# Gated delta rule and expert FFN on eight cores: levels 0 and 1 of the score tree from one product, a bank moved, f in fp32r parts

**Profiler page.** One profiled execution on the slowest core, in us unless ns is written; L12 is line 12 of the kernel. 1 busy time (PEld: TensorE's weight loads), 2 busy tenths in 40 slices (PEclk: granted clock), 3 DMA queues, 4 the chain that ended last, 5 costly groups with the idle time before them and its releaser, 6 DMA issues.

```text
span 649.0 us, 25701 instructions; the slowest of 8 cores (633.8 to 649.0 us)
## 1 busy us (share of the span) xinstructions
PE 563.3 (87%) x10712; PEld 460.2 (71%) x10712; DVE 468.1 (72%) x1117; ACT 401.1 (62%) x943; POOL 265.8 (41%) x351
## 2 busy tenths in 40 slices
PE   1758889898999998989898989899988989889996
PEld 1646767676777876767776766678776778778885
DVE  4568686868697768786876968677687964686676
ACT  2567476767686757576767575757576655354452
POOL 6243543535354434343444544344253324223441
PEclk9868598979899899889798989897879998889999
DMA  8011010101010101010101010101000001111430
GB/s 232 29 34 35 4 36 2 36 3 36 2 38 3 37 2 37 3 36 3 36 3 37 2 36 3 36 3 36 3 4 2 4 6 49 36 62 54 126 97 33
DMA packets 8882, 20.65 MB, mean 32 GB/s; under 512 B 1088, under 2 KB 4416, under 8 KB 8768
## 3 DMA queue, kind: packets, MB, share of 16 engines
q1 hardware_dynamic: 8768, 19.01, 9.7%
HBM read 17.96 MB, written 1.05 MB: 29 GB/s over the span
## 4 chain that ended last, share of the span: by engine, by line
PE 57%; ACT 15%; DVE 13%; issue 11%; POOL 1%; DMA 1%; POOLq 0%; DVEq 0%; ACTq 0%
PE bank L1598 8%; PE bank L1451 7%; PE bank L1452 6%; PE bank L1453 6%; PE bank L1760 5%; PE bank L1700 4%; DVE kq L963 3%; PE bank L1675 3%; ACT junk L665 2%; PE bank L1731 2%; PE bank L1708 2%; ACT L479 2%; PE bank L1512 2%; PE bank L1716 2%; ACT kqr L555 2%
## 5 line engine op out<-in xcount | busy, mean ns | idle before, releaser
L336 POOL TENSOR_TENSOR kl<-kl,tot 128x256 f32<-128x256 f32 x96 | 65.0, 677 | 155.8 <-PE bank L1598 155.8
L1598 PE MATMUL bank<-kq,kl 128*32 128x32 f32 (+1 forms) x2304 | 82.3, 219 | 12.0 <-DVE kq L963 8.9
L1598 PEld LDWEIGHTS bank<-kq,kl 128*32 128x32 f32 (+1 forms) x2304 | 69.8, 131 | 26.2 <-issue 12.5
L963 DVE TENSOR_TENSOR kq<-kq,tot 128x512 f32<-128x512 f32 x96 | 84.7, 882 | 2.7 <-PE bank L1598 2.7
L1451 PE MATMUL bank<-xhi,whi 128*128 128x512 f32 x168 | 80.7, 480 | 3.1 <-DVE xall L1127 2.1
L1452 PE MATMUL bank<-xlo,whi 128*128 128x512 f32 x168 | 69.0, 411 | 0.0
L1453 PE MATMUL bank<-xhi,wlo 128*128 128x512 f32 x168 | 68.5, 408 | 0.0
L314 POOL TENSOR_TENSOR wlo<-wraw,whi 128x768 fp32r<-128x768 f32 x18 | 34.1, 1899 | 41.4 <-ACT whi L704 41.4
L1451 PEld LDWEIGHTS bank<-xhi,whi 128*128 128x128 f32 x168 | 33.5, 200 | 17.4 <-issue 10.5
L350 POOL TENSOR_TENSOR tot<-a 128x256 f32<-128x256 f32 x16 | 9.8, 613 | 77.2 <-ACT a L543 77.2
L1760 PE MATMUL bank<-wo_sb,ogT 128*128 128x256 f32 x128 | 35.9, 406 | 5.8 <-ACT ogT L672 5.8
(11 more groups left out here) (204 smaller groups left out, 1643.9 us busy)
## 6 DMA issues: line engine op xcount, KB each, us to landing
par<-params_dram SPq DMA_DIRECT2D x16, 519.0 KB, 3.7
wraw<-ffn_dram SPq DMA_DIRECT2D x18, 384.0 KB, 3.1
xall<-x_dram SPq DMA_DIRECT2D x2, 512.0 KB, 7.7
wo_sb<-wo_dram SPq DMA_DIRECT2D x1, 1024.0 KB, 10.6
out_dram<-xall SPq DMA_DIRECT2D x2, 512.0 KB, 2.9
wfa_sb<-wfa_dram SPq DMA_DIRECT2D x1, 128.0 KB, 3.6
wga_sb<-wga_dram SPq DMA_DIRECT2D x1, 128.0 KB, 3.3
wb_sb<-wb_dram SPq DMA_DIRECT2D x1, 8.0 KB, 3.1
```

Of the source, the lines that this page charges most:

```text
L336: pool.tensor_tensor(halves(kl[:, :], w)[:, :, 0, :], src, totr.broadcast_to([P, SEQ // (2 * w), w]), ALU.mult).then_inc(s["kl_ready"], 1)
L963: dve.tensor_tensor(view, view, totl.unsqueeze(1).broadcast_to([P, 2, m, w]), ALU.mult).then_inc(s["kq_ready"], 1)
L1598: ins = pe.matmul(dst, left[:, n * P + at:n * P + at + size], right[:, :, runs, :], start=True, stop=True)
```

**Timings so far.**

| what | value |
|---|---|
| time, median of 3 runs | 652.42 us (650.45 to 653.82) |
| the profiled execution's own time | 650.48 us |
| its span on the slowest core (core 2) | 649.0 us; cores 633.8 to 649.0 |
| mean granted TensorE clock of that core | 0.900 |
| TensorE busy | 563.3 us, 87% of the span |
| VectorE busy | 468.1 us, 72% |
| ScalarE busy | 401.1 us, 62% |
| GpSimd busy | 265.8 us, 41% |
| chain that ended last, by engine | TensorE 57%, ScalarE 15%, VectorE 13%, issue 11%, GpSimd 1% |

**Reference program.**

```python
def attn(x):                              # x: 16 x 512 x 256, 8 heads of 128
    q, k, v = (silu(conv4(x @ W.T)) for W in (Wq, Wk, Wv))
    q, k = scale**2 * rmsn(q), scale * rmsn(k)
    g = -exp(A_log) * softplus(x @ Wfa.T @ Wfb.T + dt_bias)     # decay per channel
    beta = sigmoid(x @ Wb.T)
    def step(S, q_t, k_t, v_t, g_t, b_t):                       # over 512 tokens
        S = S * exp(g_t)[..., None]
        S = S + k_t (outer) (b_t * (v_t - k_t @ S))
        return S, q_t @ S
    return (rmsn(o) * o_norm_w * sigmoid(x @ Wga.T @ Wgb.T)) @ Wo.T
x = x + attn(layernorm(x))
x = x + experts(layernorm(x))             # 8 routed (top 2) and 1 shared
```

**Modification.**

- `kq` gets a plain (undecayed) and a decayed part for k and for q. A ScalarE copy `odd_copy` puts the plain odd token pairs beside the decayed ones, and one product of level 1's shape with twice the columns gives levels 0 and 1 together. Level 0's own product and its `kq` update are gone; `kq_init` is two VectorE operations, the second with the decay of two tokens already multiplied in. `kl`'s first update no longer waits for a product.
- Level 5 goes from products of 128 x 128 tokens to blocks of 32 rows.
- Half of the output projection goes to bank 7 instead of bank 0, with other waits.
- The f product is made of three fp32r products in place of one float32 product; the split weights take 896 columns rather than 768.
- The order of the operations is another on every engine, and the first three heads have an order of their own instead of `step(0)` to `step(2)`.

```diff
-        kq = [sb(f"kq{p}", [P, 2 * SEQ]) for p in range(3)]
+        kq = [sb(f"kq{p}", [P, 4 * SEQ]) for p in range(3)]
 def out_banks(j):
-    return (bank[0], bank[1]) if j < LAST else (bank[6], bank[7])
+    return (bank[7], bank[1]) if j < LAST else (bank[7], bank[6])
 # GpSimd
 def parameters_low(j):
-    pool.tensor_tensor(wlo[j % 2][:, :], par[j % 2][:, QKV:FB], ...)
+    pool.tensor_tensor(wlo[j % 2][:, :], par[j % 2][:, QKV:GB], ...)
 def kl_update(j, l):
-    pool.wait_ge(s["lvl_mm"], LEVELS * j + l + 1)
     if l == 0:
...
+        pool.wait_ge(s["decay_done"], j + 1)
+        pool.tensor_tensor(every_other(kl[:, :], 0), every_other(kqr[j % 2][:, 0:SEQ], 0),
+                           every_other(a[j % 2][:, :], 1), ALU.mult).then_inc(s["kl_ready"], 1)
+        return
+    pool.wait_ge(s["lvl_mm"], PRODS * j + l)
 # ScalarE
+def odd_copy(j):
+    after(act, s["lvl_mm"], PRODS * (j - 3) + 1)
+    act.wait_ge(s["silu_done"], 3 * j + 2)
+    dst = kq[j % 3][:, :].rearrange("p (g z m f) -> p g z m f", g=2, z=2, f=4)[:, :, 0, :, 2:4]
+    src = kqr[j % 2][:, :].rearrange("p (g m a b) -> p g m a b", g=2, a=2, b=2)[:, :, :, :, 1]
+    act.activation(dst, src, ACT.Copy).then_inc(s["odd_ok"], 1)
 # VectorE
 def kq_init(j):
-    dve.tensor_tensor(kq[j % 3][:, :].rearrange("p (g c) -> p g c", g=2), ... a ..., ALU.mult)
+    dve.tensor_tensor(dst[:, :, :, :, 0], src[:, :, :, :, 0], ... a, even pairs ..., ALU.mult)
+    dve.wait_ge(s["tot_step"], (LEVELS - 1) * j + 1)
+    dve.tensor_tensor(dst[:, :, :, :, 1], src[:, :, :, :, 1], ... tot_view(j % 2, 1) ..., ALU.mult)
 # TensorE
 def project_f(j):
-    pe.matmul(b_q[:, :], par[j % 2][:, FB:FB + P], faT[j // HEADS][:, :], start=True, stop=True)
+    three_products(b_q[:, :], whi[j % 2][:, FB:FB + P], wlo[j % 2][:, FB:FB + P], fahiT[j // HEADS][:, :],
+                   faloT[j // HEADS][:, :], True, True)
 def level(j, l):
+    if l == 1:
+        right = kq[j % 3][:, :].rearrange("p (z m f) -> p z m f", z=4, f=4)[:, :, :, 2:4]
+        for n in range(NCH):
+            for at in range(0, P, QUAD):
+                fours = slice((n * P + at) // 4, (n * P + at + QUAD) // 4)
+                dst = to[at:at + QUAD, 0:2 * P].rearrange("p (z n c) -> p z n c", z=4, c=QHALF)[:, :, n, :]
+                ins = pe.matmul(dst, left[:, n * P + at:n * P + at + QUAD], right[:, :, fours, :], ...)
+        return
-    size = QUAD if l < LOW else P
-    cols = size // 2
+    size = QUAD if l <= LOW else P
+    cols = QHALF if l < LOW else size if l == LOW else HALF
-        for at in range(0, P, size):
+        for at in range(0, P, QUAD if l < LOW else HALF if l == LOW else P):
 def chunk_outputs(j, n):
-        after(pe, s["ogt_ev"], j)
+        after(pe, s["x2_add"], 2 * j - 1)
```

More of the change, by code:

```diff
@@ L26 @@
 LEVELS = 7
+PRODS = LEVELS - 1
 LOW = 5
@@ L131, in delta_moe @@
         xn = sb("xn", [P, NCH * HID])
-        faT = [sb(f"faT{b}", [P, SEQ]) for b in range(BATCH)]
+        fahiT = [sb(f"fahiT{b}", [P, SEQ], F32R) for b in range(BATCH)]
+        faloT = [sb(f"faloT{b}", [P, SEQ], F32R) for b in range(BATCH)]
         gaT = [sb(f"gaT{b}", [P, SEQ]) for b in range(BATCH)]
@@ L168, in delta_moe @@
         tot = [sb(f"tot{p}", [P, TOT_LEN]) for p in range(2)]
-        kq = [sb(f"kq{p}", [P, 2 * SEQ]) for p in range(3)]
+        kqr = [sb(f"kqr{p}", [P, 2 * SEQ]) for p in range(2)]
+        kq = [sb(f"kq{p}", [P, 4 * SEQ]) for p in range(3)]
         kl = sb("kl", [P, SEQ])
@@ L430, in _ @@
             pool.wait_ge(s["zero_ok"], 1)
-            for i in range(NHEAD):
+            totals(0, 1)
+            totals(0, 2)
+            totals(0, 3)
+            parameters_low(1)
+            batch_rstd(0)
+            softplus_low(1)
+            totals(0, 4)
+            totals(0, 5)
+            kl_update(0, 0)
+            totals(0, 6)
+            softplus_high(1)
+            kl_update(0, 1)
+            totals(0, 7)
+            parameters_low(2)
+            totals(1, 1)
+            kl_update(0, 2)
+            totals(1, 2)
+            kl_update(0, 3)
+            softplus_low(2)
+            totals(1, 3)
+            inverse_norms(0)
+            kl_update(0, 4)
+            kl_update(0, 5)
+            softplus_high(2)
+            stage_low_weights(1)
+            stage_low_weights(2)
+            totals(1, 4)
+            totals(1, 5)
+            kl_update(0, 6)
+            kl_update(1, 0)
+            totals(1, 6)
+            totals(1, 7)
+            batch_rstd(1)
+            totals(2, 1)
+            parameters_low(3)
+            kl_update(1, 1)
+            totals(2, 2)
+            kl_update(1, 2)
+            inverse_norms(1)
+            stage_low_weights(0)
+            totals(2, 3)
+            kl_update(1, 3)
+            kl_update(1, 4)
+            softplus_low(3)
+            softplus_high(3)
+            kl_update(1, 5)
+            for i in range(3, NHEAD):
                 step(i)
+            kl_update(LAST - 1, 6)
             kl_update(LAST, 0)
+            totals(LAST, 4)
+            totals(LAST, 5)
+            totals(LAST, 6)
             totals(LAST, 7)
             kl_update(LAST, 1)
+            inverse_norms(LAST)
+            weights_low(0)
             kl_update(LAST, 2)
@@ L767, in _ @@
             exp_table()
-            for i in range(NHEAD):
-                step(i)
+            parameters_high(1)
+            tap0(0, 0)
+            decay(0)
+            tap0(0, 1)
+            tap0(0, 2)
+            softplus_abs(1)
+            softplus_exp(1)
+            ln_table()
+            softplus_max(1)
+            softplus_ln(1)
+            silu_tanh_table()
+            silu(0, 0)
+            silu(0, 1)
+            tap0(1, 0)
+            gate(0)
+            k_copy(0)
+            odd_copy(0)
@@ new lines, in _ @@
+            silu(0, 2)
+            tap0(1, 1)
+            exp_table()
+            stage_evict(1)
+            parameters_high(2)
+            decay(1)
+            tap0(1, 2)
+            softplus_abs(2)
+            softplus_exp(2)
+            x_evict(0, 2)
+            ln_table()
+            stage_exp(0)
+            softplus_ln(2)
+            silu_tanh_table()
+            x_evict(0, 3)
+            silu(1, 0)
+            silu(1, 1)
+            silu(1, 2)
+            softplus_max(2)
@@ new lines, in _ @@
+            high_level_5(0)
+            x_evict(0, 4)
+            turned_v(0)
+            gate(1)
+            at_blocks(0)
+            t64_diagonal(0)
+            tap0(2, 0)
+            turned_k(0)
+            high_level_6(0)
+            exp_table()
+            x_evict(0, 5)
+            decay(2)
+            stage_exp(1)
+            parameters_high(3)
+            tap0(2, 1)
+            k_copy(1)
+            odd_copy(1)
+            t_evict(0, 5)
+            x_evict(0, 6)
+            t_evict(0, 6)
@@ new lines, in _ @@
+            tap0(2, 2)
+            w_evict(0, 0)
+            softplus_abs(3)
+            softplus_exp(3)
+            ln_table()
+            softplus_max(3)
+            softplus_ln(3)
+            exp_table()
+            x_evict(1, 2)
+            silu_tanh_table()
+            stage_evict(0)
+            for i in range(3, NHEAD):
+                step(i)
+            silu_tanh_table()
+            silu(LAST, 0)
+            weights_high(0)
+            x_evict(LAST - 1, 3)
+            silu(LAST, 1)
@@ L1308, in _ @@
             beta_scale(0)
-            for i in range(NHEAD):
+            conv(0, 0, 1)
+            stage_late(1)
+            conv(0, 0, 2)
+            conv(0, 0, 3)
+            stage_low(0)
+            conv(0, 1, 1)
+            conv(0, 1, 2)
+            conv(0, 1, 3)
+            softplus_one(1)
+            conv(0, 2, 1)
+            softplus_rest(1)
+            conv(0, 2, 2)
+            conv(0, 2, 3)
+            kq_init(0)
+            gram_diagonal(0)
+            gram_sums(0)
+            low_evict(0, 0)
@@ new lines, in _ @@
+            conv(1, 0, 1)
+            kq_update(0, 1)
+            low_evict(0, 1)
+            conv(1, 0, 2)
+            scales(0)
+            l_times_d(0)
+            conv(1, 0, 3)
+            conv(1, 1, 1)
+            conv(1, 1, 2)
+            kq_update(0, 2)
+            conv(1, 1, 3)
+            turn_ld(0)
+            conv(1, 2, 1)
+            one_more_square(0)
+            one_less_ld(0)
+            conv(1, 2, 2)
+            t_of_fours(0)
+            low_evict(0, 2)
+            t_turn(0, 1)
@@ new lines, in _ @@
+            softplus_one(2)
+            softplus_rest(2)
+            stage_late(0)
+            conv(1, 2, 3)
+            t_update(0, 2)
+            t_turn(0, 2)
+            kq_update(0, 3)
+            low_evict(0, 3)
+            t_update(0, 3)
+            low_evict(0, 4)
+            kq_update(0, 4)
+            kq_init(1)
+            t_turn(0, 3)
+            stage_low(1)
+            kq_update(0, 5)
+            gram_diagonal(1)
+            kq_update(0, 6)
+            t_update(0, 4)
```

(118 more changed lines are left out.)

470 lines of the change are left out of this document (235 added, 235 removed).

**Predicted.** The prediction took TensorE to bound the kernel, busy 28.7 of 32.5 us a head. From 652 us it took 20, from 14 to 19 us over 16 heads and 4 at the start: 632 us, range 614 to 648.

**Effect.** Run time went up by 2.9%.

The changed kernel takes 670.54 us (median of 4 runs, 669.24 to 673.68), the kernel before 651.52 us beside it: a ratio of 1.029, 95% interval 1.024 to 1.035. It is slower by 19 us.

The account below looks back on a forecast made before the run.

Parts of the forecast that it names:

- The work in a head: On TensorE, changes to levels 0, 1, 5 and the f product save 0.9 to 1.2 us a head, 14 to 19 in all.
- what leaves TensorE counts nearly in full: Steady heads: TensorE bounds, so its 0.9 to 1.2 us less a head becomes time saved, if other engines keep slack.
- A second step: First three heads: their new order gives a few us more, as TensorE is not full there; counted as 4 us.
- The other side that was named: Every head: ScalarE's added 0.9 us delays silus and evictions, about half a microsecond more each, 661 us; slower given 0.13.

**Why the prediction was wrong.**

The forecast was 632 us, by 16 heads of 0.9 to 1.2 us less on TensorE and 4 us from the new order of the first three heads; measured were 670.5 us, where the kernel before takes 651.5. Below, figures of the median core are medians of the 8 cores of one profiled execution; its span grew by 23.5 us, from 639.9 to 663.4. Work is TensorE's busy time counted as at 2.4 GHz, that is less four tenths of its busy time at 1.2 GHz, as the same matmuls took 1.67 to 1.69 times as long there.

**The work in a head was sized rightly.** From the output of head 4 to that of head 8 the median core has 104.0 us of work before and 100.2 after, 0.95 us a head less. By the products' own durations level 0's 0.46 us went, and the joint product of levels 0 and 1 takes 0.68; level 5 went from 1.16 to 0.64 us (forecast about 0.45), and f from 1.10 to 0.91. Over the whole kernel the work fell by 10.4 us, below the 14 to 19 of the forecast. VectorE's 0.5 us a head less and ScalarE's 0.66 more came as forecast; GpSimd's busy time grew by 0.67 us a head, where 0.3 were forecast.

**The step that failed: "what leaves TensorE counts nearly in full".** That TensorE is busy for 28.7 of a head's 32.5 us was read as a bound by its work. But part of that busy time is at 1.2 GHz, and TensorE waits in every head. In the same four heads, with 3.8 us less work, the time went only from 127.4 to 126.6 us: idle time grew by 0.8 us and busy time at 1.2 GHz from 25.4 to 33.3, of which four tenths are 3.2. A run that changes nothing else says the same: with level 5 alone in blocks, in the kernel before and in its order, the median core has 6.0 us less work and 28.2 us more at 1.2 GHz, and the kernel got no faster, 655.6 us for 651.5 (ratio 1.008, 1.003 to 1.012).

**A second step had the wrong sign: the new order was to give 4 us at the start, and stood at nothing elsewhere in the sum.** The new order at both ends is the main cause that the kernel became slower, and not only no faster.

- *Both ends, 12.7 of the 23.5 us; shown.* With the first three heads run by the step function and the operations behind the last step in their old order, and no other change, the median span fell from 663.4 to 650.7 us and the kernel from a ratio of 1.029 to 1.011. Each end gave its part alone as well in the profiles: 6.2 us at the start, 6.4 at the end. What in the two orders costs the time was not taken apart.
- *From the output of head 0 to that of head 12, 10.0 us; in part argued.* There the work fell by 10.4 us and the stretch grew from 378.2 to 388.2 us: 5.4 us more idle, and 36.3 us more busy at 1.2 GHz, of which four tenths are 14.5. In a head of the changed kernel TensorE waits 1.06 us for a `kq` update that VectorE does behind parts of the softplus and the convolution, and 0.81 us for the taps of v, and the clock then stands at 0.50 for 6.7 us. When these two waits were filled with useless products, the busy time at 1.2 GHz fell from 97.3 to 43.9 us in this stretch, and with 19.5 us more work it took no more time (386.7 us). So these waits lower the clock. That the 10.0 us go back to them isn't shown: of the twelve intervals between outputs four grew by 2.0 to 2.9 us and the others changed by -1.1 to 0.4, and no run took the four apart.

**The new products can't do without a new order.** In the old order, with the old banks, they took 683 us: the f product in fp32r parts has to wait for GpSimd to split its weights (17.3 us in 11 heads), a dependency that the forecast counted only as 0.3 us of GpSimd's time, with room.

**The other side that was named** had ScalarE's added copy delay every head by half a microsecond, 661 us in all. The direction was right and a part of the mechanism stands in the trace: the joint product waits 0.37 us a head for a ScalarE copy right behind the odd copy, 4.4 us in the heads 0 to 12 (mean of 8 cores). The larger wait on ScalarE there, 9.9 us where it was 2.7, isn't the odd copy's, which ScalarE does only behind it: the new order moved the turning of k away from between the two products that this copy lies between. No run undid that alone. VectorE, whose work had become less, ends more of TensorE's waits than ScalarE does (21.3 against 14.6 us), and the larger part of the loss is in the clock and at the ends.

**What stays open.** That less activity as such costs clock does not hold in the changed kernel: level 5 made whole again there left the time at 1.2 GHz as it was (154.0 against 155.9 us), and the median span grew by 8.4 us with 9.9 us more work. In the kernel before, level 5 in blocks did come with more time at 1.2 GHz, and why is open. How much the bank move alone did is open, as it was only undone together with the order; the joint product of levels 0 and 1 and the f product in parts were not run alone either.

**What to carry to other kernels.**

Before counting work taken off a busy engine as time, look at where in the period it waits, for whom, and at which clock it works right behind: there the saving may become a longer wait. A busy share over the span can't tell this, since an engine at half its clock looks busy (here 567.6 us for 368 matmuls fewer, where it was 563.3); compare the count of matmuls or the work at full clock instead. An order of operations is a change of its own: put it back alone, one stretch at a time, and cut both traces at an instruction that every period has.

**What the runs showed of the hardware.**

- TensorE's granted clock stayed at 0.50, which is 1.2 GHz, for 6.7 us in which the engine was busy for 6.57, after a stretch in which it had worked for 1.52 of 3.40 us. With that stretch filled (3.44 of 4.00 us) the clock was 1.00 in the 6 us behind it. The Trainium skill, page "TensorE: Matmul & The Clock Gate", section "Part 1: The HAM clock gate", calls the throttled state the default, which activity releases. The filled waits agree with it (97.3 us at 1.2 GHz became 43.9), the next point does not.
- Activity at another place did not help: three useless products more a head, behind a wait and ahead of level 5, came with 19.6 us more, not less, at 1.2 GHz.
- Useless matmuls put into waits cost about what they gave back: 19.5 us more work in twelve heads, which took 386.7 us in place of 388.2.
- At 1.2 GHz the same matmuls took 1.67 to 1.69 times as long as at 2.4 GHz, not twice, over the 8 cores of each of four kernels: the 8 products of level 5 in blocks, 128 x 32 weights by 64 columns, took 1.07 us against 0.64.
